# A gated delta-rule attention kernel on one core: another order of the prologue

## What was changed

All of it lies ahead of the first period.

- x is loaded once, into `acc`, all eight chunks without waiting for the conditioning; the gathered matrices move to `solve`. The conditioning goes round three pairs of PSUM banks instead of two. The copies into `cw_blk` are shared by DVE and ACT.
- The gate matmuls move behind the first q/k stage (three of eight chunks into its end). Two chunks share a bank by a weight window that puts one on partitions 0 to 63 and the other on 64 to 127, so the gate arithmetic works on 128 partitions with half as many elements each. The running sum is one `tensor_tensor_scan` on DVE, with a mask that sets it back every 32 elements. Decays and betas are stored by head and loaded by sequence.
- GpSimd makes the differences of head 0 behind the first seven parts of its solve, and the weight split of head 2 comes behind seven steps of the solve instead of ahead of them. `decay_exp(0)` comes behind the third chunk of the second q/k stage.
- The loops of the q/k stages are unrolled.

```diff
-        cums_d = nc.dram_tensor("cums_d", [B, NVH, T], F32, kind="Internal").ap()
+        cums_d = nc.dram_tensor("cums_d", [NVH, NTOK], F32, kind="Internal").ap()
...
-        xs = solve[:, 4096:4096 + 2 * QC * HID].rearrange("p (b q h) -> p b q h", b=2, q=QC)
-        early = acc[:, :, :].rearrange("p q h -> p (q h)")
-        gath = early[:, 0:T * T]
-        cw = early[:, 1024:1024 + NQUAD * T].rearrange("p (q d) -> p q d", d=T)
-        graw = early[0:2 * NVH, 4096:4096 + NTOK]
-        gtmp = early[0:2 * NVH, 0:NTOK]
-        wab_in = wvz_in[:, 0:KH * P].rearrange("p (k n) -> p k n", n=P)
-        gsum = [early[:, 0:1024].rearrange("p (h t) -> p h t", t=T),
-                early[:, 1024:2048].rearrange("p (h t) -> p h t", t=T)]
+        gath = solve[:, 4096:4096 + T * T]
+        cw = solve[:, 5120:5120 + NQUAD * T].rearrange("p (q d) -> p q d", d=T)
+        GG = NCH // 2
+        graw = solve[:, E0:E0 + GG * CH]
+        gtmp = solve[:, X0:X0 + GG * CH]
+        first_of = mixf[:, 0:GG * CH]
+        AB = 2 * NVH
+        wab_in = wvz_in[:, 0:KH * 3 * AB].rearrange("p (k n) -> p k n", k=KH)
+        wab_hi, wab_lo = (w[:, :, :].rearrange("p a b -> p (a b)")[:, 0:KH * 3 * AB].rearrange("p (k n) -> p k n", k=KH)
+                          for w in (wvz_hi, wvz_lo))
+        cond_banks = ((psA[:, :], psB[:, :]), (psT[:, :], psO[:, :]), (psW[:, 0:CH], psW[:, CH:2 * CH]))
+        gate_banks = (psS[:, :], psW[:, 0:CH])
...
+            xq = x.rearrange("(g q b) c h -> g (b c) q h", q=QC, b=QB)
+
+            def load_x(g):
+                sp.dma_start(acc[:, g * QC:(g + 1) * QC, :], xq[g]).then_inc(ld_xs[g], 16)
+
             sp.dma_start(idx[:, 0:1], itok_set).then_inc(ld_idx, 16)
-            for dst, src in ((ident[:, :], ident_in), (nw[:, :], norm_w),
-                             (small[0:2 * NVH, 0:2], gate_col)):
-                sp.dma_start(dst, src).then_inc(ld_const, 16)
-            sp.dma_start(wab_in, w_ab).then_inc(ld_const, 16)
-            sp.dma_start(wqk_in[:, :], w_qk[0]).then_inc(ld_wqk, 16)
-
+            load_x(0)
+            load_x(1)
...
             sp.wait_ge(ld_gath, 16)
             sp.dma_start(gathered_d, gath).then_inc(st_gath, 16)
+            sp.dma_start(wqk_in[:, :], w_qk[0]).then_inc(ld_wqk, 16)
             sp.wait_ge(st_gath, 16)
             sp.dma_start(cw, gathered_d.rearrange("(q b) (c d) -> (b c) q d", b=QB, d=T)).then_inc(ld_cw, 16)
-            xq = x.rearrange("(g q b) c h -> g (b c) q h", q=QC, b=QB)
-            for p in range(2):
-                sp.dma_start(xs[:, p], xq[p]).then_inc(ld_xs[p], 16)
             for g in range(2, NCH):
-                sp.wait_ge(cond_mm, g - 1)
-                sp.dma_start(xs[:, g % 2], xq[g]).then_inc(ld_xs[g % 2], 16)
+                load_x(g)
+            for dst, src in ((ident[:, :], ident_in), (nw[:, :], norm_w), (gate_cols[:, :], gate_col)):
+                sp.dma_start(dst, src).then_inc(ld_const, 16)
+            sp.dma_start(wvz_in[:, 0:KH * 3 * AB], w_ab).then_inc(ld_const, 16)
+            sp.wait_ge(wqk_ready, 2)
+            sp.dma_start(wqk_in[:, :], w_qk[1]).then_inc(ld_wqk, 16)
             sp.wait_ge(wab_split, 1)
             sp.dma_start(wvz_in[:, :], w_vz[0]).then_inc(ld_wvz, 16)
             sp.dma_start(wo_in[:, :], w_o[0]).then_inc(ld_wo, 16)
-            sp.wait_ge(wqk_ready, 2)
-            sp.dma_start(wqk_in[:, :], w_qk[1]).then_inc(ld_wqk, 16)
-
-            sp.wait_ge(g_dve, 4)
-            sp.dma_start(gates_d[0:NVH], graw[0:NVH]).then_inc(st_gates, 16)
-            sp.wait_ge(st_gates, 16)
-            sp.dma_start(gsum[0], gates_d[0:NVH].rearrange("h (b t) -> b h t", t=T)).then_inc(ld_gates, 16)
-            sp.wait_ge(g_sum, 5)
-            sp.dma_start(cums_d, gsum[1]).then_inc(st_cums, 16)
+
             beta_v = gates_d[NVH:2 * NVH].rearrange("(k v) (b t) -> k b v t", v=NV, t=T)
-            cums_v = cums_d.rearrange("b (k v) t -> k b v t", v=NV)
+            cums_v = cums_d.rearrange("(k v) (b t) -> k b v t", v=NV, t=T)
+
+            def by_head(rows):
+
+                return rows.rearrange("h (n m c) -> m h n c", m=2, c=CH)
+
+            def store_gates(dst, src, row0, done):
+                for m in range(2):
+                    r0 = m * AB + row0
+                    sp.dma_start(by_head(dst)[m], src[r0:r0 + NVH, :].rearrange("h (n c) -> h n c", c=CH)).then_inc(done, 16)
...
-            sp.wait_ge(st_cums, 16)
+            products(0)
+            load_prods(0)
+            sp.wait_ge(g_cums, 2)
+            store_gates(cums_d, gtmp, 0, st_cums)
+            sp.wait_ge(betas_act, 1)
+            store_gates(gates_d[NVH:2 * NVH], graw, NVH, st_betas)
+            sp.wait_ge(st_cums, 32)
             load_decays(0)
+            sp.wait_ge(st_betas, 32)
+            load_betas(0)
+            load_qk(2)
             sp.wait_ge(diff_ready, 1)
             load_decays(1)
-            sp.wait_ge(betas_act, 1)
-            sp.dma_start(gates_d[NVH:2 * NVH], graw[NVH:2 * NVH]).then_inc(st_betas, 16)
-            products(0)
-            load_prods(0)
-            sp.wait_ge(st_betas, 16)
-            load_betas(0)
-            load_qk(2)
-
-            sp.dma_start(acc[:, :, :], x.rearrange("(q b) c h -> (b c) q h", b=QB)).then_inc(ld_x, 16)
             load_qk(3)
...
+            pool.memset(mixf[:, GG * CH:], 0.0)
+            pool.memset(first_of, 1.0).then_inc(mask_set, 1)
+            pool.wait_ge(mask_set, 1)
+            pool.memset(first_of.rearrange("p (b t) -> p b t", t=T)[:, :, 0:1], 0.0).then_inc(mask_set, 1)
...
-            pool.memset(mixf, 0.0).then_inc(zero_mix, 1)
-            pool.wait_ge(cond_mm, NCH)
-            pool.memset(mix[:, :, :, :], 0.0)
-
-            pool.wait_ge(ld_gates, 16)
-            for n, sh in enumerate((1, 2, 4, 8, 16)):
-                a, b = gsum[n % 2], gsum[(n + 1) % 2]
-                if n:
-                    pool.wait_ge(g_sum, n)
-                pool.tensor_copy(b[:, :, 0:sh], a[:, :, 0:sh])
-                pool.tensor_tensor(b[:, :, sh:T], a[:, :, sh:T], a[:, :, 0:T - sh], ALU.add).then_inc(g_sum, 1)
+            pool.wait_ge(ld_const, 16 * 4)
+            split(wab_hi, wab_lo, wab_in, wab_split, 1)
+            qk_rest(1)
...
-            differences(0)
-            qk_rest(1)
             first_parts = solve_parts(0, 1)
             for n, (piece, _) in enumerate(first_parts):
-                if n == BEFORE_STEPS - 1:
+                if n == 1 + N_POW + 2:
+                    vz_rest(0)
+                    pool.wait_ge(g_cums, 2)
+                    pool.memset(first_of, 0.0).then_inc(zero_mix, 1)
+                    pool.wait_ge(st_cums, 32)
+                    pool.memset(mix[:, :, :, :], 0.0)
+                    pool.wait_ge(st_betas, 32)
+                    differences(0)
+                if n == BEFORE_STEPS + 6:
                     qk_rest(2)
-                    vz_rest(0)
                 piece()
             differences(1)
...
-            pe.wait_ge(zero_cw, 2)
+            pe.wait_ge(zero_cw, 3)
             for g in range(NCH):
-                pe.wait_ge(ld_xs[g % 2], 16 * (g // 2 + 1))
-                if g >= 2:
-                    pe.wait_ge(cond_hi, g - 1)
-                    pe.wait_ge(cond_lo, g - 1)
+                pe.wait_ge(ld_xs[g], 16)
+                if g >= 3:
+                    pe.wait_ge(cond_hi, g - 2)
+                    pe.wait_ge(cond_lo, g - 2)
                 for k in range(KH):
                     for q in range(QC):
-                        mm = pe.matmul(qk_banks[g % 2][k][:, q * P:(q + 1) * P], xs[:, g % 2, q, k * P:(k + 1) * P],
+                        mm = pe.matmul(cond_banks[g % 3][k][:, q * P:(q + 1) * P], acc[:, g * QC + q, k * P:(k + 1) * P],
                                        cw_blk[:, g * QC + q, :], start=True, stop=True)
                 mm.then_inc(cond_mm, 1)
-            pe.wait_ge(wab_split, 1)
-            pe.wait_ge(cond_lo, NCH)
-            pe.wait_ge(cond_hi, NCH)
-            with pe.Fori(0, NCH // 2) as g2:
-                for p, ps in ((0, psR), (1, psS)):
-                    g = g2 * 2 + p
-                    n = 0
-                    pe.wait_ge(gate_ev, g2 * 2 + p + 1)
-                    three(ps[:, :], wvz_hi, wvz_lo, 0, bass.ds(g2 * (2 * CH) + p * CH, CH)).then_inc(gate_mm, 1)
+
+            def gates_of(g):
+
+                n, m = g // 2, g % 2
+                ps = gate_banks[n % 2]
+                if m == 0 and n >= 2:
+                    pe.wait_ge(gate_ev, n - 1)
+                win = slice(AB - AB * m, 3 * AB - AB * m)
+                i = 0
+                for k in range(KH):
+                    for w, x_ in ((wab_hi, xhi), (wab_lo, xhi), (wab_hi, xlo)):
+                        mm = pe.matmul(ps, w[:, k, win], x_[:, k, g * CH:(g + 1) * CH],
+                                       start=(m == 0 and i == 0), stop=(m == 1 and i == 3 * KH - 1))
+                        i += 1
+                if m == 1:
```

(181 more changed lines are left out.)

## The computation

```python
x1 = einsum('bct,bcd->bdt', x, cond_weights[itok_set])      # the conditioning
q, k, v = silu(causal_conv4(x1 @ W_qkv))                     # q, k: 16 heads; v: 32 heads
beta  = sigmoid(x1 @ W_b)                                    # the gates, 32 heads
decay = exp(-exp(A_log) * softplus(x1 @ W_a + dt_bias))
for t in range(32):                                          # q, k normalized
    state = state * decay[t]
    delta = (v[t] - k[t] @ state) * beta[t]
    state = state + outer(k[t], delta)
    o[t]  = q[t] @ state
y = rmsnorm(o * silu(x1 @ W_z)) * norm_w
x = x + y @ W_out
x = x + ffn(adapter_linear(x))
```

## The kernel as it stood

| what | value |
|---|---|
| median of three runs | 2570.71 us (2569.6 to 2570.99) |
| the profiled execution | 2569.33 us, span 2567.5 us |
| granted TensorE clock, mean | 0.977 |
| TensorE matmul (PE) busy | 2417.3 us, 94% |
| weight load (PEld) busy | 2060.6 us, 80% |
| VectorE (DVE) busy | 1951.5 us, 76% |
| GpSimd (POOL) busy | 1829.6 us, 71% |
| ScalarE (ACT) busy | 1418.5 us, 55% |

### One profiled run, no edit

The page is one execution under the profiler, slowest core; times in us unless marked ns, Lnnn a source line. Parts: engine busy times, 40 slices in busy tenths (PEclk is TensorE's granted clock), DMA queues, the critical chain, the costliest instruction groups (busy, mean ns, idle before and its releaser), DMA issues.

```text
span 2567.5 us, 71463 instructions
## 1 busy us (share of the span) xinstructions
PE 2417.3 (94%) x29120; PEld 2060.6 (80%) x29120; DVE 1951.5 (76%) x3293; ACT 1418.5 (55%) x2774; POOL 1829.6 (71%) x1831
## 2 busy tenths in 40 slices
PE   5574999999999999999999999999999989899998
PEld 4463888888888888888888888888887778788887
DVE  3676888888888888888888888888886778632221
ACT  2763566666666666666666666666664444323231
POOL 2287979797979797979797979797979872432222
PEclk9787999999999999999999999999999999999999
DMA  3232020303030303030303030302021111000000
GB/s 114 67 101 66 14 73 15 73 15 73 15 73 15 73 16 73 14 73 14 73 14 73 14 73 14 73 21 67 24 59 43 27 34 61 1 9 16 8 16 17
DMA packets 244637, 110.12 MB, mean 43 GB/s; under 512 B 220080, under 2 KB 233136, under 8 KB 239792
## 3 DMA queue, kind: packets, MB, share of 16 engines
q1 hardware_dynamic: 176608, 88.31, 13.3%
q10 hardware_dynamic: 67584, 17.05, 2.9%
q0 software_dynamic: 144, 0.52, 0.1%
HBM read 65.74 MB, written 40.11 MB: 41 GB/s over the span
## 4 chain that ended last, share of the span: by engine, by line
PE 69%; POOL 11%; issue 11%; ACT 4%; DVE 4%; DMA 1%; SPq 0%; POOLq 0%; ACTq 0%; DVEq 0%
PE psW L806 12%; PE psA L684 12%; PE psB L684 12%; PE psS L684 11%; PE psO L796 9%; PE psT L777 4%; POOL solve L233 3%; POOL step_tmp L231 3%; POOL mixbuf L663 3%; PE psR L787 3%; PE psR L725 2%; DVE conv L1280 1%; PE psR L731 1%; PE psW L880 1%; POOL rstd L577 1%
## 5 line engine op out<-in xcount | busy, mean ns | idle before, releaser
L1311 DVE SCALAR_TENSOR_TENSOR acc<-psW,rstd,acc 128x256 f32<-128x256 f32 x1024 | 424.5, 477 | 184.2 <-POOL rstd L577 106.6
L1280 DVE SCALAR_TENSOR_TENSOR conv<-psA,taps_v,conv 128x496 f32<-128x496 f32 (+2 forms) x768 | 548.7, 714 | 19.2 <-ACT conv L1063 1.2
L1280 DVE SCALAR_TENSOR_TENSOR conv_half<-psS,taps_qk,conv_half 128x496 f32<-128x496 f32 (+2 forms) x648 | 463.0, 715 | 15.2
L233 POOL TENSOR_TENSOR solve<-solve,step_tmp 128x62 f32<-128x62 f32 (+17 forms) x496 | 441.9, 891 | 38.9
L577 POOL TENSOR_TENSOR rstd<-ms,half 128x4 f32<-128x4 f32 x256 | 258.0, 1008 | 264.6 <-ACT ms L1098 264.5
L231 POOL TENSOR_TENSOR step_tmp<-solve 128x62 f32<-128x62 f32 (+17 forms) x496 | 408.8, 824 | 29.4
L806 PE MATMUL psW<-wo_hi,y_halves 128*128 128x256 f32 x2048 | 401.8, 294 | 4.2 <-DVE acc L1311 1.9
L796 PE MATMUL psO<-mixbuf,vtok 128*128 128x128 f32 x2048 | 298.1, 289 | 52.1 <-DMA mixbuf<-mix_d 33.7
L806 PEld LDWEIGHTS psW<-wo_hi,y_halves 128*128 128x128 f32 x2048 | 318.1, 192 | 7.6 <-DVE wo_lo L1327 5.6
L796 PEld LDWEIGHTS psO<-mixbuf,vtok 128*128 128x128 f32 x2048 | 249.6, 192 | 58.1 <-DMA mixbuf<-mix_d 34.1
L806 PE MATMUL psW<-wo_lo,y_halves 128*128 128x256 f32 x1024 | 290.9, 284 | 0.0
(11 more groups left out here) (258 smaller groups left out, 5619.4 us busy)
## 6 DMA issues: line engine op xcount, KB each, us to landing
prods_d<-rows ACTq DMA_DIRECT2D x128, 130.0 KB, 3.0
solve<-prods_d SPq DMA_DIRECT2D x16, 1040.0 KB, 7.4
mix_d<-solve SPq DMA_DIRECT2D x16, 1024.0 KB, 4.8
mixbuf<-mix_d SPq DMA_DIRECT2D x128, 112.0 KB, 3.5
wvz_in<-in_w_vz SPq DMA_DIRECT2D x16, 516.0 KB, 5.2
wqk_in<-in_w_qk SPq DMA_DIRECT2D x16, 260.0 KB, 2.7
solve<-in_x SPq DMA_DIRECT2D x8, 512.0 KB, 4.0
wo_in<-in_w_o SPq DMA_DIRECT2D x16, 256.0 KB, 5.4
```

The source lines that it names most:

```text
L233: lambda: eng.tensor_tensor(rows_, rows_, tmp, ALU.subtract))
L1280: return dve.scalar_tensor_tensor(d, s, w[:, TAPS - 1 - j:TAPS - j], d, ALU.mult, ALU.add)
L1311: last = dve.scalar_tensor_tensor(acc[:, quad + q, :], psWv[:, q, :], rstd[:, par, q:q + 1], acc[:, quad + q, :], ALU.mult, ALU.add)
```

## On the chip

The kernel now needs 1.5% less time.

| | before | after |
|---|---|---|
| median of four runs | 2570.15 us (2568.22 to 2570.99) | 2531.47 us (2528.66 to 2532.06) |
| the profiled execution's span | 2567.5 us | 2529.7 us |
| GpSimd starts the last scaling of head 0's solve | 216.07 us | 178.92 us |
| TensorE's first matmul with the mixing matrices | 230.12 us | 193.43 us |

The ratio is 0.9848, with a 95% interval from 0.9831 to 0.9865: 1.5% faster. Of the 37.8 us that the span lost, 37.2 are gone when the last scaling starts; the 16 periods and the feed-forward block behind it take 2350.8 us after and 2351.4 before (span less that start).

A forecast was written before the change was run, and what follows sets the result against it. The prediction took the prologue as a serial relay, not bound by any one engine. VectorE's solve share ending near 184 instead of 216 us moves all later work up 32 us, giving 2538 us, range 2527 to 2549.

The forecast's parts named there:

- x loaded ahead, three bank pairs: Conditioning in the prologue: runs at its matmul pace, at most twice 1.16 us a chunk, and ends near 37 us.
- Stage one near 41 to 74 us: First q/k stage on VectorE: starts near 41 instead of 80 us, takes 32 us and ends near 74.
- The gates behind it at 24 us: Gate matmuls, ScalarE and VectorE passes behind stage one: together some 24 us, so stage two starts near 98, not 126.50 us.
- The strongest counter-case: Scan on VectorE ahead of stage two: 20 ns an element instead of 1, 41 us, about 2577 us; slower had 0.03.
- The decay exponential inside stage two gives back 3 us: Second q/k stage: the decay exponential now lies inside it and gives back about 3 us of the gain.
- VectorE 27 us ahead by its third stage: VectorE before its share of the first head's solve: gains only 27 us, 5.03 us of it idle time before.
- GpSimd gains 39 us, and VectorE ends the solve: First head's solve: seven steps ahead of the weight split gain GpSimd some 39 us; VectorE's share ends near 184 us.
- VectorE's share at 21.7 us: VectorE's share of the first head's solve: takes 21.7 us and ends near 184 instead of 216 us.

## Afterwards

### Why the prediction was right, and which terms were off

**The main cause.** The prologue is a relay, and its largest leg has gone from the front: before, VectorE stood or worked at the gates for 35.1 us between the conditioning and the first q/k stage; after, 0.9 us. The gates come back as a longer pause between stage one and stage two, 26.2 instead of 14.4 us, so the net is 22.5 us of the 37.2 by which GpSimd's last scaling of the first solve starts earlier. Two things make it that. The arithmetic has half the elements per partition: with the five long passes done twice the kernel took 2544.8 instead of 2531.5 us, 13.3 us more. And the place lets GpSimd's share of the first solve run beside it: with the same new gates put back ahead of the first stage the kernel took 2548.7 us, 17.3 us more, although stage two started only 8.9 us later there. The rest is the conditioning (6.9 us), stage one (1.8 us), and what VectorE no longer waits or loses at the solve (5.1 and 4.3 us), less 3.3 us in stage two. The costs of the undone parts overlap and do not add up to the gain.

**x loaded ahead, three bank pairs: right, with two sizes that offset each other.** The prediction had the conditioning end near 37 us; it ended at 38.3 (45.2 before). The pace was sized at 2.3 us a chunk at most and was 1.8 from the third chunk on, but the first matmul came 1.2 us later than before (18.68 us), and the first two chunks took 3.6 and 2.7 us. With the transfers held back and two bank pairs the kernel took 2539.0 us, 7.5 us more, and TensorE waited for x in each of the six held chunks. The whole loss reached the end. What the third bank pair is worth by itself was not measured.

**Stage one near 41 to 74 us: right in mechanism, its end 4 us late.** It ran from 39.2 to 69.9 us. About half of the 4 us is the start: the prediction left 4 us between the conditioning and the first tap, and it was 0.9. The other half is the length, 33 us from 41 to 74 (32 were named) against 30.7. Why the stage became shorter is open. VectorE's own unrolling is not the reason: with its loop back, the stage took 30.8 us. Before, the stage began behind an idle TensorE, at a granted clock of 0.50 until 88 us, and after at 1.00; but with the new gates put back ahead of it, it also began at 0.50 and took 31.0 us. The loops of TensorE and ScalarE, gone as well, were not put back in any run.

**The gates behind it at 24 us: 2 us short, and not for one reason.** The pause was 26.2 us. The terms that were named (five chunks at 1.40 us, two ScalarE passes with a table load each, three VectorE passes at half of their rows before) add up to about 19 us; some 5 us of the 24 had no term. In the trace the last gate matmul ended 10.9 us behind VectorE's last tap, where 7.0 were named, and the three VectorE passes took 8.0 us, where 5.6 were. The scan makes most of the latter: it was taken at half of a 4.42 us pass over 4096 elements, 2.2 us, and took 4.42 us for 2048 elements, 2.16 ns an element. With stage one over 4 us early, stage two still started at 96.0 us, against 98 predicted. The strongest counter-case, a scan of 20 ns an element, was off by a factor of nine.

**The decay exponential inside stage two gives back 3 us: right, rather low.** VectorE waited 4.08 us once, and the leg grew by 3.3 us. In four other runs (the weight split ahead of all steps, x held back, the passes doubled, VectorE's loop) it grew by 4.6 to 4.8 us.

**VectorE 27 us ahead by its third stage: right by luck.** It came 27.8 us earlier. But 28 us less the 3 that the exponential gives back is 25, not 27. The number held because stage two started 31.2 us earlier on VectorE (127.20 to 96.03 us) and not 28, and lost 3.3 us.

**GpSimd gains 39 us, and VectorE ends the solve: right.** GpSimd reached the steps that it shares with VectorE 40.3 us earlier, the weight split of head 2 came 27.8 us earlier, VectorE started its share at 161.45 us (162 predicted), and GpSimd waited 2.48 us for it at the end. With the weight split put back ahead of all steps GpSimd arrived 10.6 us later and the end moved by 7.5 us, 7.9 us in the time.

**VectorE's share at 21.7 us: mis-sized, and the largest miss.** It took 17.5 us from its start to GpSimd's last scaling. That is 4.3 of the 6.5 us by which 2538 was too slow. The 21.7 us came from a solve in which the two engines worked in step; in the changed kernel GpSimd is 7.3 us ahead (154.12 against 161.45 us) and works on shorter rows or is done. With the weight split back, they started in step and it took 21.7 us again. So a duration was carried over from one overlap to another.

### What to carry to other kernels

In a prologue that hands over from engine to engine, write down each leg on the engine that ends it, and move first what needs no result of the leg that it blocks; its worth is the parallel work that can start sooner, not only the shift of the next leg. A duration read from a trace holds for the overlap and the clock in which it was measured: take it again when a move changes what runs beside it. Doubling the passes in the new place is a cheap check on whether they are hidden there, though the added passes can be slowed by what they run beside, as here (13.3 us for 11.7 us of passes). And redo the chain of differences: here 28 less 3 was written as 27, and a second error made it fit.

### What the runs showed of the hardware

VectorE and GpSimd slow each other down when both work on tiles in SBUF. The same VectorE multiply of 128x112 took 0.47 us in the kernel before, with GpSimd in its own steps, and 0.27 us in the changed kernel, behind GpSimd's last step, which ended at 176.43 us:

```profile
212.42 0.47 DVE L231 TENSOR_TENSOR step_tmp<-solve 128x112 f32<-128x112 f32 x1
```

```profile
176.67 0.27 DVE L235 TENSOR_TENSOR step_tmp<-solve 128x112 f32<-128x112 f32 x1
```

It works both ways. Four powers on GpSimd took 11.88 us in the kernel before and 15.66 us in the changed kernel, where the softplus sum and the scan run on VectorE at the same time (88.04 to 94.8 us): the first took 2.90 us, the third 5.00. With the new gates ahead of the first stage, and so not beside the powers, each took 2.90 to 2.94 us again. With the long passes doubled, a GpSimd split took 6.45 instead of 2.39 us. The Trainium skill, "SBUF — State Buffer", section "Who interferes with whom", says that a VectorE instruction with two SBUF inputs contends with a GpSimd instruction that reads SBUF. The traces agree by these numbers. It also says that the port pair which the two engines share is an exclusive lock; no run here shows how long one engine holds it against the other.

`tensor_tensor_scan` over 128x2048 in fp32 took 4.42 us, 1.9 times the 2.29 us of the `scalar_tensor_tensor` of the same size just ahead of it.
